# The last four output tiles of an attention layer: eight on-chip additions become accumulating transfers

## The chip, the cores and the metric

The kernel runs on all 8 cores of one Trainium2 chip, one batch element of `x` on each core, with no exchange between cores. Its time is the device time in microseconds of the slowest core. Three runs of the kernel before gave 621.76, 622.13 and 622.50, with a median of 622.13. The profiled execution, from which all rows below come, took 622.12.

## The reference

For each of 8 batch elements, `x` is 2048 tokens by 1024 values, float32. It is normalised (layer norm), and two branches read the result:

```
xn   = layernorm(x)
attn = causal softmax attention(xn), 16 heads of 64, rotary in half of them,
       a distance decay in half of them;  s = attn @ w_o
ffn  = xn @ weight.T + (1/16) * sum_e gate_e * (lora_V_e @ (lora_U_e @ xn))
y    = x + s * silu(ffn)
```

What matters here is the last line: an output tile is the product of two terms, `s` and `silu(ffn)`, plus the residual `x`.

## The kernel before

The tokens lie in 16 tiles of 128 (`y_t[0]` to `y_t[15]`), and in 4 chunks of 512. Attention runs chunk by chunk, in 8 pairs of heads, in 320 steps in all (`STEPS`). A step is a score product on TensorE, an exponential on ScalarE (L676), for steps on the diagonal a mask on GpSimd (L997), and the weighted sum on TensorE (L553). Between the steps TensorE does "units" of other work from a list, `all_units`: projections, gates ("g"), the feed-forward products ("f"), and output projections ("o" for tiles 0 to 11, "w" for tiles 12 to 15). VectorE takes each unit's result out of PSUM in `evict`. The order of every engine is written out by hand in five programs, one for each engine.

Tiles 0 to 11 are finished in the steady part. For tiles 12 to 15 `w_o` has 8 blocks, one for each pair of heads, and the last two pairs are late. So a "w" unit sums only six of the blocks. `evict` multiplies that by the activated feed-forward term (L806) and adds it (L809) to `part_buf`, an SBUF buffer that had been loaded with `x` (L1046). This is a partial result: `x + s' * silu(ffn)` with six of eight blocks. Tile 15 is an exception, since its two "w" units stay in PSUM and are not evicted: its `part_buf` holds plain `x`.

After the last step comes the tail, in the order `FINAL`: tiles 12, 13, 15, 14, each in two halves of 512 columns, so eight products and eight additions of 128x512 float32. TensorE makes the missing two blocks (L587). VectorE multiplies them by the feed-forward term (`final_product`, L898) into `ff_buf`. Then `ff_buf` is added to `part_buf`, five times on GpSimd (L1013, the entries of `FINAL_POOL`) and three times on VectorE (`final_sum`, L906). Each half tile is then stored: SP issues the five of GpSimd (L1078), ScalarE's queue the three of VectorE (L696). SP's last waits (L1080, L1081) hold the kernel until all stores have landed.

Several waits tie the tail together. Matmul group n (0 to 7) of the tail needs a free PSUM bank: groups 2 and 3 wait for product n-2, groups 6 and 7 for product n-4. Groups 4 and onward also wait for the second half of the last pair's normalisation (`normalize_last(1)`, L873 on VectorE), which stands in VectorE's order between products 1 and 2. Product n waits for group n.

Of the kernel before, what the change touches and what calls it, by code (L numbers as in the profile page):

```python
# [153 lines left out]


FINAL = ((12, 0), (12, 1), (13, 0), (13, 1), (15, 0), (15, 1), (14, 0), (14, 1))
FINAL_POOL = ((12, 0), (12, 1), (13, 0), (15, 0), (14, 0))


def all_units():  # L160
# [90 lines left out]
def build():  # L251
# [30 lines left out]
    def sem(name):  # L282
        cm = nc.semaphore(name)
        ctx.append(cm)
        return cm.__enter__()
# [54 lines left out]
    def ff_buf(j):  # L340
        if j < 12:
            return wv_f32[:, (j % 2) * D:(j % 2) * D + D]
        lo = 2048 * (j - 12)
        return QO[:, lo:lo + 2048].bitcast(F32)
# [4 lines left out]
    def part_buf(j):  # L349
        lo = 2048 * (j - 12)  # L350
        return xnT[:, lo:lo + 2048].bitcast(F32)
# [25 lines left out]
    d_res = [sem(f"d_res{k}") for k in range(2)]  # L377
    d_part = [sem(f"d_part{k}") for k in range(4)]
    v_wm = sem("v_wm")
    p_out = sem("p_out")  # L380
    d_st = [sem(f"d_st{k}") for k in range(2)]
    v_const = sem("v_const")
    a_invxi = sem("a_invxi")
# [207 lines left out]
    def scalar_program(scalar):  # L591
# [99 lines left out]
                scalar.activation(gst[:, 3:4], onec[:], AF.Ln, bias=zeroc[:, 0:1], scale=1.0)  # L691
        for half in range(2):
            last_inverse_den(half)
        for n, (i, k) in enumerate(u for u in FINAL if u not in FINAL_POOL):
            scalar.wait_ge(v_out, 24 + n + 1)
            scalar.dma_start(y_t[i][:, 512 * k:512 * k + 512],  # L696
                             part_buf(i)[:, 512 * k:512 * k + 512]).then_inc(d_st[i % 2], 16)

    def vector_program(vector):
        vector.memset(zeroc[:], 0.0)  # L700
# [196 lines left out]
            vector.wait_ge(pe_fin, n + 1)  # L897
            vector.tensor_tensor(u, final_bank(i, k), u, ALU.mult).then_inc(v_fin, 1)  # L898

        def final_sum(n):  # L900
            i, k = FINAL[n]
            u = ff_buf(i)[:, 512 * k:512 * k + 512]
            part = part_buf(i)[:, 512 * k:512 * k + 512]
            vector.wait_ge(v_fin, n + 1)
            vector.wait_ge(d_part[i - 12], 16)
            vector.tensor_tensor(part, u, part, ALU.add).then_inc(v_out, 1)  # L906

        todo = list(all_units())
        statistics(0)
# [42 lines left out]
        normalize_last(1)  # L952
        final_product(2)
        final_product(3)
        final_sum(3)
        final_product(4)
        final_product(5)
        final_sum(5)
        final_product(6)
        final_product(7)  # L960
        final_sum(7)

    def gpsimd_program(gpsimd):
        def load_qk(g):
            for k in range(2):
                lo = 4096 * g + 2048 * k
                gpsimd.dma_start(wqk[:, lo:lo + 2048],
                                 w_qk[:, lo:lo + 2048]).then_inc(d_wqk[2 * g + k], 16)

        gpsimd.wait_ge(v_const, 1)  # L970
        gpsimd.affine_select(ident[:], ident[:], pattern=[[1, 128]], base=0,
                             channel_multiplier=-1, compare_op=ALU.is_equal,
                             fill=0.0).then_inc(p_ident, 1)
        gpsimd.wait_ge(d_x[1], 16)
        gpsimd.dma_start(wqk[:, 0:2048], w_qk[:, 0:2048]).then_inc(d_wqk[0], 16)
        gpsimd.wait_ge(d_x[2], 16)
        gpsimd.dma_start(wqk[:, 2048:4096], w_qk[:, 2048:4096]).then_inc(d_wqk[1], 16)
        gpsimd.wait_ge(d_x[3], 16)
        gpsimd.dma_start(wv[:, 0:4096], w_v[:, 0:4096]).then_inc(d_wv[0], 16)
        for k in range(2):  # L980
            for g in range(1, 3):
                lo = 4096 * g + 2048 * k
                gpsimd.dma_start(wqk[:, lo:lo + 2048],
                                 w_qk[:, lo:lo + 2048]).then_inc(d_wqk[2 * g + k], 16)
        gpsimd.dma_start(wv[:, 4096:8192], w_v[:, 4096:8192]).then_inc(d_wv[1], 16)
        load_qk(3)
        gpsimd.dma_start(wgu[:], w_gu).then_inc(d_wgu, 16)
        gpsimd.dma_start(wvl[:], w_vlT).then_inc(d_wvl, 16)

        loaded = 0  # L990
        for s, (c, p, t) in enumerate(STEPS):
            if t >= 4 * c:
                pre = 128 * t - 512 * c
                blk = P[:, 1024 * (s % NP):1024 * (s % NP) + 1024].rearrange(
                    "p (k q) -> p k q", k=2)[:, :, pre:pre + 128]
                gpsimd.wait_ge(a_exp, s + 1)
                gpsimd.affine_select(blk, blk, pattern=[[0, 2], [1, 128]], base=0,  # L997
                                     channel_multiplier=-1, compare_op=ALU.is_ge,
                                     fill=0.0).then_inc(p_mask, 1)
            if loaded == 0 and UNITS_BY[s] > LAST_LOW:  # L1000
                loaded = 1
                gpsimd.wait_ge(pe_fill, LAST_LOW + 1)
                gpsimd.dma_start(wff, w_ffT).then_inc(d_wff, 16)
            if loaded == 1 and UNITS_BY[s] > LAST_HIGH:
                loaded = 2
                gpsimd.wait_ge(pe_fill, LAST_HIGH + 1)
                gpsimd.dma_start(wo, w_o).then_inc(d_wo, 16)
        for i, k in FINAL_POOL:
            u = ff_buf(i)[:, 512 * k:512 * k + 512]
            part = part_buf(i)[:, 512 * k:512 * k + 512]  # L1010
            gpsimd.wait_ge(v_fin, FINAL.index((i, k)) + 1)
            gpsimd.wait_ge(d_part[i - 12], 16)
            gpsimd.tensor_tensor(part, u, part, ALU.add).then_inc(p_out, 1)  # L1013

    def sync_program(sync):
        def load_x(i):
            sync.dma_start(x_stage(i), x_t[i]).then_inc(d_x[i % 4], 16)

        def transpose_x(i):
            sync.wait_ge(v_xn, i + 1)  # L1020
            lo = (i // 4) * 4096
            dst = xnT[:, lo:lo + 4096].rearrange("p (d n) -> p d n", n=512)
            sync.dma_start(dst[:, :, (i % 4) * 128:(i % 4) * 128 + 128], xn_stage(i),
                           transpose=True).then_inc(d_tr[i], 16)
            if i + 4 < NT:
                load_x(i + 4)

        def load_res(j):
            if j >= 2:
                sync.wait_ge(d_st[j % 2], 32 * (j // 2))  # L1030
            sync.dma_start(res_buf(j), x_t[j]).then_inc(d_res[j % 2], 16)

        def after(kind, i, k):
            if kind in ("q", "k") and pair_is_rope(k):
                ri = rope_index(i, k, kind == "k")
                if ri % 8 == 7 and i + 1 < NC:
                    sync.wait_ge(v_u, ri + 1)
                    sync.wait_ge(v_fill, UNIT_AT[kind, i, k] + 1)
                    sync.dma_start(trig[:], c_trig[:, (i + 1) * 2 * CW:(i + 2) * 2 * CW]).then_inc(d_trig, 16)
            elif kind == "f" and k == 0 and i < 12:  # L1040
                sync.wait_ge(pe_fill, UNIT_AT["v", NT - 1, 1] + 1)
                load_res(i)
                if i == 9:
                    sync.wait_ge(pe_fill, UNIT_AT["f", 7, 1] + 1)
                    for j in range(12, NT):
                        sync.dma_start(part_buf(j), x_t[j]).then_inc(d_part[j - 12], 16)  # L1046
            elif kind == "g":
                sync.wait_ge(v_tg, i + 1)
                if i >= 2:
                    sync.wait_ge(pe_fill, UNIT_AT["f", i - 2, 1] + 1)  # L1050
                sync.dma_start(tgT[:, (i % 2) * ER:(i % 2) * ER + ER],
                               tg[:, (i % 2) * ER:(i % 2) * ER + ER],
                               transpose=True).then_inc(d_tg[i % 2], 16)
            elif kind == "o":
                sync.wait_ge(v_out, 2 * i + k + 1)
                sync.dma_start(y_t[i][:, 512 * k:512 * k + 512],
                               res_buf(i)[:, 512 * k:512 * k + 512]).then_inc(d_st[i % 2], 16)

        todo = list(all_units())
        for i in range(4):  # L1060
            load_x(i)
        sync.wait_ge(d_wv[0], 16)
        for i in range(4, 8):
            sync.wait_ge(v_xn, i - 3)
            load_x(i)
        handled = 0
        for s in range(NSTEP):
            if s in NORM_AT:
                transpose_x(NORM_AT[s])
            while handled < UNITS_BY[s]:  # L1070
                after(*todo[handled])
                handled += 1
        while handled < NUNIT:
            after(*todo[handled])
            handled += 1
        for n, (i, k) in enumerate(FINAL_POOL):
            sync.wait_ge(p_out, n + 1)
            sync.dma_start(y_t[i][:, 512 * k:512 * k + 512],  # L1078
                           part_buf(i)[:, 512 * k:512 * k + 512]).then_inc(d_st[i % 2], 16)
        sync.wait_ge(d_st[0], 16 * NT)  # L1080
        sync.wait_ge(d_st[1], 16 * NT)  # L1081

    with nc.Block() as block:
        block.tensor(tensor_program)
# [27 lines left out]
```

## Time and profile before

| what | value |
|---|---|
| median of 3 runs | 622.13 us (621.76 to 622.50) |
| the profiled execution | 622.12 us |
| its span on the slowest core (core 2) | 620.6 us |
| spans of the 8 cores | 617.2 to 620.6 us |
| busy share of TensorE, VectorE, ScalarE, GpSimd | 90%, 57%, 60%, 11% |
| HBM read, written | 40.03 MB, 8.39 MB |

The page's busy shares are means over the whole span. The span runs from the first to the last instruction of a core, and 1.52 us of the profiled execution's 622.12 lie outside it. The last 17 us, after the last attention step begins to end, look different from the rest. There TensorE has little left, and views of that stretch alone are what counts.

### The profile page before, as it was taken

The page shows a single profiled execution, that of the slowest core. Times are in us where ns is not written, and L with a number is a line of the kernel's source. Part 1 is how long each engine was busy: PE and PEld are TensorE (multiplying, and loading weights), DVE is VectorE, ACT ScalarE, POOL GpSimd, SP SyncE. Part 2 cuts the span into 40 slices and gives each one's busy share as a digit, 9 for nine tenths or more (in the row PEclk, how much of TensorE's full clock was granted, in tenths as well). Part 3 has the DMA queues.
Part 4 walks back from the last instruction along what each step waited for, and adds up shares of the span by engine and source line. Part 5 has one row for each costly group of instructions (what it writes and reads, how often), then busy time and mean ns, then how long its engine had stood idle before and what let it go on. Part 6 is the DMA issues. An engine that isn't in the chain of part 4 may idle for free.

```text
span 620.6 us, 14705 instructions; the slowest of 8 cores (617.2 to 620.6 us)
## 1 busy us (share of the span) xinstructions
PE 556.3 (90%) x5152; PEld 262.5 (42%) x5152; DVE 353.2 (57%) x682; ACT 370.0 (60%) x460; POOL 70.7 (11%) x152
## 2 busy tenths in 40 slices
PE   1887898999999999999989999999999999997793
PEld 0444444444444444444334444444444444443241
DVE  6547878876765433343442246747574846564556
ACT  2212443346777778888868776656665765675450
POOL 2201111111111120110101010010101010101014
PEclk9998999999999999999999999999999999999898
DMA  8999632250100000025052012222222262110003
GB/s 185 166 215 186 145 68 53 52 120 2 35 20 18 18 1 2 3 35 103 2 91 49 1 38 68 75 72 71 71 71 72 71 224 87 39 37 6 0 2 137
DMA packets 27434, 42.01 MB, mean 68 GB/s; under 512 B 16722, under 2 KB 16850, under 8 KB 26852
## 3 DMA queue, kind: packets, MB, share of 16 engines
q1 hardware_dynamic: 24448, 28.84, 16.1%
q0 software_dynamic: 2016, 11.03, 10.9%
q10 hardware_dynamic: 900, 1.21, 0.7%
q8 instruction: 44, 0.72, 0.5%
q14 instruction: 26, 0.21, 0.1%
HBM read 40.03 MB, written 8.39 MB: 78 GB/s over the span
## 4 chain that ended last, share of the span: by engine, by line
PE 70%; DVE 11%; issue 9%; ACT 6%; DMA 2%; DVEq 1%; ACTq 0%; SPq 0%
PE psF L436 39%; PE psO L553 16%; PE psS L527 10%; ACT P L676 5%; PE psS L533 4%; PE psF L437 1%; DMA QO<-x 1%; DVE rot L771 1%; DMA tgT<-tg 1%; DVE oc L852 1%; DVE wv L800 1%; DVE oc L857 1%; DVE VA L750 1%; DVE stats L733 1%; DVE stats L734 1%
## 5 line engine op out<-in xcount | busy, mean ns | idle before, releaser
L676 ACT ACTIVATE P<-psS,biasc 128x1024 bf16<-128x1024 f32 (+1 forms) x320 | 298.1, 981 | 126.9 <-PE psS L527 63.4
L436 PE MATMUL psF<-xnT,wqk 128*64 128x512 bf16 x512 | 127.8, 391 | 6.3 <-DVE QO L781 1.9
L437 PE MATMUL psF<-xnT,wqk 128*64 128x512 bf16 x512 | 128.2, 392 | 0.0
L527 PE MATMUL psS<-QO,KT 64*128 64x512 bf16 (+3 forms) x640 | 103.8, 352 | 18.1 <-ACT P L676 17.0
L997 POOL TENSOR_SCALAR_AFFINE_SELECT P<-P 128x256 bf16<-128x256 bf16 x128 | 55.2, 441 | 512.4 <-ACT P L676 512.1
L553 PE MATMUL psO<-P,VA 128*64 128x512 bf16 (+3 forms) x636 | 111.6, 349 | 0.3 <-DVE oc L851 0.2
L553 PE MATMUL psO<-P,ones 128*64 128x512 bf16 (+3 forms) x636 | 109.8, 349 | 0.6 <-DVE oc L852 0.6
L436 PEld LDWEIGHTS psF<-xnT,wqk 128*64 128x64 bf16 x512 | 51.5, 112 | 66.6 <-issue 31.7
L436 PE MATMUL psF<-wqk,xnT 128*64 128x512 bf16 x256 | 65.2, 381 | 5.8 <-DVE wv L800 3.8
L527 PEld LDWEIGHTS psS<-QO,KT 64*128 64x128 bf16 x640 | 28.1, 93 | 89.3 <-issue 80.8
L437 PE MATMUL psF<-wqk,xnT 128*64 128x512 bf16 x256 | 65.5, 383 | 0.0
L436 PE MATMUL psF<-wv,xnT 128*64 128x512 bf16 x256 | 62.1, 382 | 3.0 <-DVE KT L781 1.8
L437 PE MATMUL psF<-wv,xnT 128*64 128x512 bf16 x256 | 62.2, 382 | 0.0
L436 PE MATMUL psF<-wqk,QO 128*64 128x512 bf16 x244 | 60.8, 386 | 0.5 <-DVE QO L873 0.5
L437 PE MATMUL psF<-wqk,QO 128*64 128x512 bf16 x244 | 60.8, 387 | 0.0
L533 PE MATMUL psS<-ramp,onex 64*128 64x512 bf16 (+3 forms) x320 | 54.9, 349 | 0.0
L786 DVE CAST VA<-psF 128x512 bf16<-128x512 f32 x32 | 22.1, 690 | 56.0 <-PE psF L437 56.0
L771 DVE TENSOR_TENSOR rot<-psF,trig 128x512 bf16<-128x512 f32 x32 | 22.1, 690 | 51.7 <-PE psF L437 51.6
L437 PEld LDWEIGHTS psF<-xnT,wqk 128*64 128x64 bf16 x512 | 51.5, 112 | 0.0
L553 PEld LDWEIGHTS psO<-P,VA 128*64 128x64 bf16 x636 | 37.7, 110 | 28.8 <-issue 1.7
L553 PEld LDWEIGHTS psO<-P,ones 128*64 128x64 bf16 x636 | 37.7, 110 | 28.6 <-issue 1.8
L436 PEld LDWEIGHTS psF<-wqk,xnT 128*64 128x64 bf16 x256 | 25.0, 109 | 34.7 <-issue 17.7
(109 smaller groups left out, 660.2 us busy)
## 6 DMA issues: line engine op xcount, KB each, us to landing
wv<-x SPq DMA_DIRECT2D x12, 512.0 KB, 3.6
y<-wv SPq DMA_DIRECT2D x24, 256.0 KB, 2.4
QO<-x SPq DMA_DIRECT2D x8, 512.0 KB, 7.4
KT<-x SPq DMA_DIRECT2D x8, 512.0 KB, 6.4
wqk<-w_qk POOLq DMA_DIRECT2D x8, 512.0 KB, 22.6
wv<-w_v POOLq DMA_DIRECT2D x2, 1024.0 KB, 25.4
wqk<-w_ffT POOLq DMA_DIRECT2D x1, 2048.0 KB, 15.6
wqk<-w_o POOLq DMA_DIRECT2D x1, 2048.0 KB, 16.1
```

Of the source, the lines that this page charges most:

```text
L436: tensor.matmul(out[0:64, :], weights[:, 0:64], moving, start=start, stop=stop)
L437: return tensor.matmul(out[64:128, :], weights[:, 64:128], moving, start=start, stop=stop)
L527: mm = tensor.matmul(psS[:, lo + pre:lo + 512], KT[rows, kt:kt + 128], QO[rows, q + pre:q + 512], start=True, stop=not decay)
L533: mm = tensor.matmul(psS[:, lo + pre:lo + 512], onex[rows, 128 * (p // 2):128 * (p // 2) + 128], ramp[rows, x + pre:x + 512], start=False, ...
L553: mm = tensor.matmul(home[64 * k:64 * k + 64, 512 * bank + pre:512 * bank + 512], v_weights(t, p, k) if bank == 0 else ones64[:], P[:, lo ...
L676: scalar.activation(dst[:, :, pre:512], src[:, :, pre:512], AF.Exp, bias=biasc[:, 0:1], scale=0.125).then_inc(a_exp, 1)
L733: vector.bn_stats(stats[:, 0:6], xv[:, 0:512])
L734: vector.bn_stats(stats[:, 6:12], xv[:, 512:1024]).then_inc(v_stat, 1)
L750: vector.tensor_scalar(xn_stage(i), xv, mv[:, 0:1], mv[:, 2:3], ALU.subtract, ALU.mult).then_inc(v_xn, 1)
L771: vector.tensor_tensor(u, src, trig[:, CW:2 * CW], ALU.mult).then_inc(v_u, 1)
L786: vector.tensor_copy(VA[:, lo:lo + 512], src).then_inc(v_fill, 1)
L997: gpsimd.affine_select(blk, blk, pattern=[[0, 2], [1, 128]], base=0, channel_multiplier=-1, compare_op=ALU.is_ge, fill=0.0).then_inc(p_mas ...
```

## The change

The eight additions of the tail go. Instead:

- SP stores the partial result of each of the four tiles to the output itself, one store of 512 KB for each tile, at the place of the tile's second "w" unit in SP's order. Tiles 12 to 14 wait for the eviction of that unit, tile 15 for the load of its `x`. All four count on `d_base`.
- GpSimd, after its last mask, waits until all four base stores have landed. Then it waits for each product in turn and issues a transfer of `ff_buf` to the output with `accum_op=ALU.add`: the transfer adds the product to what stands in the output. There are eight, 256 KB each.
- VectorE's three `final_sum` and GpSimd's five additions are gone, and so are the eight plain stores of SP and ScalarE's queue.
- The last waits of SP now cover the stores of tiles 0 to 11 and the eight accumulating transfers.

```diff
-FINAL_POOL = ((12, 0), (12, 1), (13, 0), (15, 0), (14, 0))
...
-        for n, (i, k) in enumerate(u for u in FINAL if u not in FINAL_POOL):
-            scalar.wait_ge(v_out, 24 + n + 1)
-            scalar.dma_start(y_t[i][:, 512 * k:512 * k + 512],
-                             part_buf(i)[:, 512 * k:512 * k + 512]).then_inc(d_st[i % 2], 16)
...
         final_product(3)
-        final_sum(3)
         final_product(4)
         final_product(5)
-        final_sum(5)
         final_product(6)
         final_product(7)
-        final_sum(7)
...
-        for i, k in FINAL_POOL:
-            u = ff_buf(i)[:, 512 * k:512 * k + 512]
-            part = part_buf(i)[:, 512 * k:512 * k + 512]
-            gpsimd.wait_ge(v_fin, FINAL.index((i, k)) + 1)
-            gpsimd.wait_ge(d_part[i - 12], 16)
-            gpsimd.tensor_tensor(part, u, part, ALU.add).then_inc(p_out, 1)
+        gpsimd.wait_ge(d_base, 16 * 4)
+        for n, (i, k) in enumerate(FINAL):
+            gpsimd.wait_ge(v_fin, n + 1)
+            gpsimd.dma_start(y_t[i][:, 512 * k:512 * k + 512],
+                             ff_buf(i)[:, 512 * k:512 * k + 512],
+                             accum_op=ALU.add).then_inc(d_acc, 16)
...
+            elif kind == "w" and k == 1:
+                if i < NT - 1:
+                    sync.wait_ge(v_fill, UNIT_AT["w", i, 1] + 1)
+                else:
+                    sync.wait_ge(d_part[3], 16)
+                sync.dma_start(y_t[i], part_buf(i)).then_inc(d_base, 16)
...
-        for n, (i, k) in enumerate(FINAL_POOL):
-            sync.wait_ge(p_out, n + 1)
-            sync.dma_start(y_t[i][:, 512 * k:512 * k + 512],
-                           part_buf(i)[:, 512 * k:512 * k + 512]).then_inc(d_st[i % 2], 16)
-        sync.wait_ge(d_st[0], 16 * NT)
-        sync.wait_ge(d_st[1], 16 * NT)
+        sync.wait_ge(d_st[0], 16 * (NT - 4))
+        sync.wait_ge(d_st[1], 16 * (NT - 4))
+        sync.wait_ge(d_acc, 16 * len(FINAL))
```

## Rows read from the trace of the kernel before

**Rows 1.** Page head; chain of waits, 590 to 621: start us, us, what.

```profile
span 620.6 us, 14705 instructions; the slowest of 8 cores (617.2 to 620.6 us)
...
608.03 1.26 DVE QO L873
...
612.11 1.28 DVE QO L898 x2
...
614.73 1.29 DVE QO L898 x2
616.18 1.25 DVE xnT L906
```

**Rows 2.** Timeline of VectorE and GpSimd: start us, us, instruction [idle before].

```profile
603.29 0.69 DVE L809 TENSOR_TENSOR xnT<-psF,xnT 128x512 f32<-128x512 f32 x1 [0.17 <-DVE psF L806]
606.84 1.28 DVE L898 TENSOR_TENSOR QO<-psS,QO 128x512 f32<-128x512 f32 x2
608.03 1.25 DVE L873 TENSOR_TENSOR QO<-oc 128x256 bf16<-128x256 f32 x1
609.20 1.27 DVE L898 TENSOR_TENSOR QO<-psS,QO 128x512 f32<-128x512 f32 x2
610.65 1.54 DVE L906 TENSOR_TENSOR xnT<-QO,xnT 128x512 f32<-128x512 f32 x1 [0.17 <-DVE QO L898]
...
607.73 3.91 POOL L1013 TENSOR_TENSOR xnT<-QO,xnT 128x512 f32<-128x512 f32 x3 [4.84 <-DVE QO L898]
```

**Rows 3.** Instructions of L873 (durations in ns) and timeline of TensorE's tail.

```profile
L873 DVE TENSOR_TENSOR QO<-psO,oc x1: 411/411/411, 604.6 to 604.6; 128x256 bf16<-128x256 f32 x1
...
607.66 0.38 PE L436 MATMUL psS<-wqk,QO 128*64 128x512 bf16 x1 [0.74 <-DVE QO L898]
608.26 0.38 PE L436 MATMUL psS<-wqk,QO 128*64 128x512 bf16 x1
608.47 0.38 PE L436 MATMUL psS<-wqk,QO 128*64 128x512 bf16 x1
609.42 0.38 PE L436 MATMUL psF<-wqk,QO 128*64 128x512 bf16 x1 [0.54 <-DVE QO L873]
```

**Rows 4.** Timelines: DMA issues by SP, ScalarE's queue and GpSimd.

```profile
609.08 8.22 SPq L1078 DMA_DIRECT2D y<-xnT  x5
617.51 0.34 ACTq L696 DMA_DIRECT2D y<-xnT  x1
...
9.73 0.72 POOL L975 DMA_DIRECT2D wqk<-w_qk  x1 [5.25 <-DMA QO<-x]
...
13.35 0.53 POOL L979 DMA_DIRECT2D wv<-w_v  x1 [1.89 <-DMA KT<-x]
18.94 0.54 POOL L988 DMA_DIRECT2D wvl<-w_vlT  x1
...
274.34 0.55 POOL L1003 DMA_DIRECT2D wqk<-w_ffT  x1 [9.98 <-PE psF L437]
```

**Rows 5.** DMA rate in 40 slices: first of 609 to 613, second of 274.3 to 278.3.

```profile
GB/s 0 0 0 0 0 0 0 0 0 266 430 389 348 389 369 348 82 0 0 0 0 0 0 246 410 430 328 410 369 348 82 0 0 0 0 184 369 430 410 328
...
GB/s 0 0 0 0 0 0 0 0 0 0 0 0 0 0 0 0 0 0 0 0 0 0 0 0 328 0 492 164 328 655 328 164 164 0 0 0 0 0 0 0
```

**Rows 6.** DMA issues: tiles, KB each, median us to landing; then L696's landing range.

```profile
y<-xnT SPq DMA_DIRECT2D x5, 256.0 KB, 2.0
wv<-x SPq DMA_DIRECT2D x12, 512.0 KB, 3.6
wqk<-w_ffT POOLq DMA_DIRECT2D x1, 2048.0 KB, 15.6
wvl<-w_vlT POOLq DMA_DIRECT2D x1, 256.0 KB, 44.4
...
DMA to landing us min/median/max: 2.2/2.2/2.7
```

**Rows 7.** DMA queue of GpSimd's transfers, 0 to 130 us: packets, MB, share.

```profile
q0 software_dynamic: 1728, 6.83, 33.2%
```

More of the change, by code:

```diff
@@ L379, in build @@
     v_wm = sem("v_wm")
-    p_out = sem("p_out")
+    d_base = sem("d_base")
+    d_acc = sem("d_acc")
     d_st = [sem(f"d_st{k}") for k in range(2)]
@@ L898, in final_product @@
             vector.tensor_tensor(u, final_bank(i, k), u, ALU.mult).then_inc(v_fin, 1)
-        def final_sum(n):
-            i, k = FINAL[n]
-            u = ff_buf(i)[:, 512 * k:512 * k + 512]
-            part = part_buf(i)[:, 512 * k:512 * k + 512]
-            vector.wait_ge(v_fin, n + 1)
-            vector.wait_ge(d_part[i - 12], 16)
-            vector.tensor_tensor(part, u, part, ALU.add).then_inc(v_out, 1)
         todo = list(all_units())
@@ L1007, in gpsimd_program @@
                 gpsimd.dma_start(wo, w_o).then_inc(d_wo, 16)
-        for i, k in FINAL_POOL:
-            u = ff_buf(i)[:, 512 * k:512 * k + 512]
-            part = part_buf(i)[:, 512 * k:512 * k + 512]
-            gpsimd.wait_ge(v_fin, FINAL.index((i, k)) + 1)
-            gpsimd.wait_ge(d_part[i - 12], 16)
-            gpsimd.tensor_tensor(part, u, part, ALU.add).then_inc(p_out, 1)
+        gpsimd.wait_ge(d_base, 16 * 4)
[4 more added lines that the diff above has]
+                             accum_op=ALU.add).then_inc(d_acc, 16)
     def sync_program(sync):
```

## The prediction

> **What bounds the kernel now.** I looked first at the spans of the cores, then at the chain of waits over the last 30 us, then at the timeline of that stretch engine by engine, and last at the DMA views. Over the whole span TensorE is the bound, but the change touches nothing before about 580 us, so only the tail counts. There the chain [rows 1] leaves TensorE: from 608.03 on it is VectorE that ends last, with one short return to TensorE at 609.42 [rows 3]. The chain's last entry is the addition L906, from 616.18 to 617.43. ScalarE's queue issues its store at 617.51 and that lands after at most 2.7 us [rows 4, 6], at 620.2. Another 0.4 us close the span at 620.6.
>
> The reader is to see two things in the timeline [rows 2]. First, work that has one shape has two prices. `normalize_last(0)` took 0.41 us [rows 3], while `normalize_last(1)`, the same size, took 1.25; it ran beside GpSimd's addition, which began at 607.73. The additions L906 took 1.25 to 1.54 us, against 0.69 for L809, an addition of 128x512 float32 with one operand in PSUM. Second, products cost 0.60 us each back to back (606.84 to 608.03 for two), and they are delayed by what stands between them. Product 4 began at 612.11, right at the end of L906, with TensorE long done.
>
> **What the change takes away.** I lay the tail out again from the rows. Products 0 and 1 stay at 606.84 and 607.43, so product 0 is there at about 607.5 and product 1 at 608.1. The normalisation, without GpSimd beside it, runs 608.03 to 608.44. Matmul group 2 ran from 607.66 and group 3 from 608.26 with its second block at 608.47 [rows 3]; blocks follow one another in 0.21 us. Group 4 then starts at about 608.7 instead of 609.42. Product 2 starts at 608.4, product 3 at 609.0, products 4 and 5 at 609.6 and 610.2, with groups 4 and 5 done at 609.3 and 609.75. Groups 6 and 7 wait for products 2 and 3 (done at 609.1 and 609.7) and are ready at 610.2 and 610.5. So products 6 and 7 start at 610.8 and 611.4, and the last product is there at 612.1. Before, products 6 and 7 ended at 616.02, so VectorE gains 3.9 us, and the last addition with its 1.25 us and hand-over is gone too: the last data that can be stored are ready 5.4 us before the 617.51 of now.
>
> **What it adds.** The base stores. Those of tiles 12 and 13 lie in a stretch with almost no transfers; nothing waits for them apart from the wait for all four. Tile 14's can be issued when the eviction L809 that began at 603.29 is over, at 604.0. Tile 15's stands behind it in SP's order though it needs nothing new, so 1 MB starts there. A plain 256 KB store of the tail lands in 2.0 us and its bytes take 0.7 us, slices 9 to 16 of the first strip [rows 5, 6]. Three more such quarters give 604.05 + 2.0 + 2.1 = 608.2; by the 512 KB loads, which land in 3.6 us, it is 604.05 + 3.6 + 1.4 = 609.05. I take 608.6, between them. GpSimd waits for this ahead of its first transfer, and product 0 has then been ready for 1.1 us. So the base stores are not hidden: they hold back the first accumulating transfer by about a microsecond. Behind this wait GpSimd's queue holds only the other seven transfers.
>
> The issues. GpSimd issued ten transfers between 13.35 and 19.48 [rows 4], 0.61 us each. The eight would be issued from 608.6 to 613.5, each later than its product (the eighth at 612.9, its product at 612.1).
>
> The start. For a plain store from SP the issue at 609.08 is followed by bytes at 609.9: 0.8 us. For GpSimd's own transfer of `w_ffT` the issue at 274.34 is followed by bytes only at 276.7, slice 24 of the second strip: 2.35 us [rows 4, 5]. The accumulating transfers are of that queue, so the first bytes move at 608.6 + 2.35 = 610.95. The Trainium skill, page "DMA: Bandwidth & Descriptors", section "Latency and other measured facts", gives about 1 us to the first byte for GpSimd's path and about 0.6 for SP's. The row disagrees by more than a microsecond and I go by the row; by the page the end would come 1.35 us earlier than in my sum.
>
> The pace. No transfer of this trace adds. I bound the time of one of 256 KB from both sides. From below it is a plain store, 0.7 us of bytes. From above it is GpSimd's queue at its most crowded: 6.83 MB [rows 7] moved between the first issue at 9.73 plus the 2.35 of above, 12.1, and 18.94 + 44.4 = 63.3, when `wvl` landed; that is 51.2 us, or 1.97 for each 256 KB (0.262 MB), with SP's loads beside them. Between them is what an addition in the output needs: 256 KB read from SBUF, 256 KB read from the output, 256 KB written. If the engines are bound by what they read, this is twice the plain pace, 1.4 us. The row nearest in kind is `w_ffT`. It is converted on the way, so it reads 512 KB for each 256 KB landed, and it moved eight such pieces between 276.7 and 289.94 less 0.45 for the closing: 12.8 us, 1.6 each [rows 6]. I take 1.4, because half of the reads here come from SBUF, and keep 1.6 for the range. The Trainium skill, page "Collectives: The Full Stack", section "The bandwidth ceiling: the fold count and why AG ≠ RS ≠ AR", says that a reducing transfer runs at half the rate of a copy since it reads two sources (62.28 against 32.35 GB/s). That would be an estimate of 0.7 x 1.93 = 1.35 us and an end 0.4 us earlier; no row of this trace can show it.
>
> The end. From the last bytes to landing it is 0.4 us (bytes of the store issued at 609.08 end at 610.7, it lands at 611.1), and 0.4 to the span's end.
>
> **The sum.** 608.6 + 2.35 + 8 x 1.4 + 0.4 + 0.4 = 622.95, against 620.6: 2.35 us slower. The 1.52 us outside the span stay, so the profiled execution of 622.12 becomes 624.5, which also stands for the median, 622.13. In short, the compute ends 5.4 us earlier, but the eight transfers were overlapped with the compute before, at 0.7 us each, and now stand nearly whole behind it: at 612.1, when compute is over, not even the first has fully moved. With 1.26 and 1.8 us for a transfer, the sum gives 623.4 and 627.7.
>
> **Rivals.** (a) The adding is free: the engines read both operands beside the write at the pace of a plain store, 0.7 us. Then the issue paces them: the last is issued at 608.6 + 7 x 0.61 = 612.9, its bytes begin at 615.2 and end at 615.9, the span ends at 616.7. That is 3.9 us faster, 618.2. For it speaks that in the strip a store leaves the engines idle half of the time [rows 5]; against it, that during its bytes they are full. Faster by over 0.2% is reached as long as a transfer takes under 0.95 us.
>
> (b) Gains and losses cancel: with 0.95 to 1.26 us a transfer, the span ends between 619.4 and 621.8; at 1.1 it ends at 620.55, and the time is 622.1. This is the case where the read of the output partly hides.
>
> (c) The engines do not keep several additions in flight, and each row of 2 KB pays for its own round trip to the output. Each of the 16 engines has 8 rows of a transfer. If a row costs 0.31 us, a transfer takes 2.5 us and the end is 608.6 + 2.35 + 20 + 0.8 = 631.75: 11.2 us slower, 633.3. Even the crowded 1.97 gives 627.5, thus 629.0. For it speaks only that no row here shows a read and a write of one address tied together; against it, that 512 KB loads from HBM land in 3.6 us and hide such trips.
>
> (d) The removed interference was not interference. If `normalize_last(1)` costs 1.25 us by itself, the last product comes at 612.9, which is at the last issue and changes nothing: in my sum the compute is no longer on the path.
>
> **How the numbers follow.** A measurement of this kernel can tell about 0.2%, 1.24 us, from no change. I give the forecast (1.26 to 1.8 us a transfer) 0.37, the free addition (a) 0.24, the tie (b) 0.20, and the slow addition (c, over 1.8) 0.19. Faster is 0.24, same 0.20, slower 0.56. The likeliest case is 624.5 with its own range 623.4 to 627.7. The range for 8 in 10 reaches down to (a) with an earlier start, 617.8, and up to 631, a transfer of 2.2 us.
>
> **What would show each step.** The timeline of VectorE should have eight products with nothing between 2 and 7, a normalisation of 0.41 us, and its last product ending near 612.1. The wait of GpSimd ahead of its first transfer should be released by a DMA, the base store, at 608.2 to 609.1. The issues should be about 0.6 us each. The chain of waits should end in DMA, and the DMA strip should be solid from 611 to the end. The landing times of the eight should grow from the first to the last, if the pace of 1.4 and not the issue is the bound. The forecast is wrong if those landing times are all alike (then the issue paces, case a), or if the busy strip is long with a low rate, as in (c).

## The result, and the profile after

The changed kernel takes 630.45 us (630.24 to 631.49 in 4 runs) against 622.32 for the kernel before (4 runs). The ratio is 1.0132, with a 95% interval of 1.0115 to 1.0150: it is 8.2 us slower. In some executions of any of these kernels the cores of one die show a lower granted clock and the time is some per cent longer; all medians and ratios, here and below, leave those out. The forecast was 624.5, 2.4 us slower. The profiled execution took 630.38, with a span of 628.8 us. Its slowest core is core 7, whose tail begins 0.29 us earlier than that of core 2 before (606.55 against 606.84 for product 0, [rows 2]), so times below can be compared nearly as they stand.

VectorE and GpSimd in the timeline of the kernel after (start us, us, instruction, idle before):

```profile
606.55 1.28 DVE L894 TENSOR_TENSOR QO<-psS,QO 128x512 f32<-128x512 f32 x2
607.74 0.42 DVE L869 TENSOR_TENSOR QO<-oc 128x256 bf16<-128x256 f32 x1
608.10 1.29 DVE L894 TENSOR_TENSOR QO<-psS,QO 128x512 f32<-128x512 f32 x2
609.31 1.28 DVE L894 TENSOR_TENSOR QO<-psF,QO 128x512 f32<-128x512 f32 x2
610.50 1.28 DVE L894 TENSOR_TENSOR QO<-psS,QO 128x512 f32<-128x512 f32 x2
...
610.17 7.09 POOL L997 DMA_DIRECT2D y<-QO  x8 [7.57 <-DVE QO L894]
```

These answer [rows 2]. The normalisation (now L869) fell from 1.25 to 0.42 us, the eight products follow one another without a gap, and the last ends at 611.78. Everything the change promised for the compute happened. But GpSimd issues nothing before 610.17, and from there on 18.6 us pass to the end of the span.

The chain of waits after (start us, us, what), from 604 to 630:

```profile
603.77 0.33 SPq L1045
...
604.22 5.30 DMA y<-xnT
...
609.62 0.53 issue
...
610.17 0.53 POOL y L997
...
613.48 2.90 POOL y L997
616.38 0.88 POOLq L1072
```

Where VectorE stood in [rows 1], there is now the base store of tile 15 (L1045): issued at 604.22, it lands 5.30 us later. Then GpSimd's issues follow. The DMA view of 604 to 629, in 40 slices of 0.625 us, with the queues and landing times of that stretch:

```profile
GB/s 52 400 380 380 393 39 46 26 0 0 0 0 66 131 177 95 52 105 161 170 164 154 180 190 206 197 187 180 170 131 85 161 177 82 59 49 23 3 0 0
...
q0 software_dynamic: 1152, 2.10, 61.7%
q1 hardware_dynamic: 288, 1.05, 10.6%
...
y<-QO POOLq DMA_DIRECT2D x8, 256.0 KB, 10.8
```

The reader sees two humps. The first is the 1 MB of base stores at 380 to 400 GB/s, with a thin trickle behind it (39, 46, 26) that lasts until 609. The second is the eight accumulating transfers, from 611.5 to about 627. It never passes 206 GB/s, it dips to 52 at about 614 and to 85 at about 623, and it runs out slowly. `q0` is the accumulating queue: 61.7% of 16 engines in 25 us is 246.8 us of engine time, or 241 ns for each of the 1024 rows of 2 KB, with the queue's small packets counted in. This is the time that a row's packet takes. Packets can overlap on an engine: from 618 to 622 the share of this queue is 119.8%. For the same 2.10 MB in the kernel before, in an equally long stretch:

```profile
q1 hardware_dynamic: 720, 1.31, 14.1%
q10 hardware_dynamic: 432, 0.79, 8.4%
```

That is 22.5%, 90 us, or 88 ns a row. An added row's packet takes 2.7 times as long as a stored one's.

### The profile page after: what moved, and what is told of

It is laid out like the page before. It is cut to its first block, busy times and chain, and to the rows that moved or that the text cites. A ratio compares the mean times of both kernels' runs of the same rounds, so it can differ in the third digit from the quotient of the medians.

```text
span 628.8 us, 14691 instructions; the slowest of 8 cores (625.0 to 628.8 us)
## 1 busy us (share of the span) xinstructions
PE 554.2 (88%) x5152; PEld 262.3 (42%) x5152; DVE 348.4 (55%) x679; ACT 369.9 (59%) x460; POOL 71.4 (11%) x155
## 4 chain that ended last, share of the span: by engine, by line
PE 65%; DVE 11%; issue 9%; ACT 6%; DMA 5%; POOL 1%; SPq 1%; DVEq 1%; ACTq 0%; POOLq 0%
PE psF L436 36%; PE psO L553 14%; PE psS L527 10%; ACT P L676 5%; PE psS L533 4%; DMA tgT<-tg 3%; DMA QO<-x 1%; DVE oc L853 1%; PE psF L437 1%; DVE rot L767 1%; DMA y<-xnT 1%; DVE wv L796 1%; DVE oc L848 1%; POOL y L997 1%; DVE VA L746 1%
```

## The experiments

Each ratio is to the kernel before, from runs on the same chip; the kernel before had a median of 623.26 beside the first four, 623.03 beside four others (whole-tile transfers, tile 15's store out of the way, three accumulating transfers, sums from PSUM) and 622.96 beside the last three. One per cent is 6.2 us. Two kernels are compared by their ratios, and each ratio's own interval reaches 0.6 to 1.5 us to either side.

### What the addition costs: plain stores in its place

The edit leaves `accum_op` out. Each half tile of the output then holds its last product alone: the partial result under it, with the residual, is overwritten.

```diff
             gpsimd.dma_start(y_t[i][:, 512 * k:512 * k + 512],
-                             ff_buf(i)[:, 512 * k:512 * k + 512],
-                             accum_op=ALU.add).then_inc(d_acc, 16)
+                             ff_buf(i)[:, 512 * k:512 * k + 512]).then_inc(d_acc, 16)
```

> The changed kernel with the eight transfers of GpSimd as plain stores (the residual is left out of the eight half tiles). Theory A, the addition in the transfer sets the pace: a 2 KB packet falls from 178 ns of engine time to the 85 ns of plain ones, the issues (0.89 us each, 610.2 to 617.3) take over, and the time is 620 to 622. Rival B, GpSimd's queue and its descriptors set the pace whatever the transfer does: 628 to 631.

Measured: 622.05, ratio 0.9976 (0.9960 to 0.9992). Theory A holds: the addition in the transfer is worth 1.0132 - 0.9976, about 9.7 us. GpSimd's issue row and the DMA view of 603 to 628:

```profile
610.00 4.30 POOL L997 DMA_DIRECT2D y<-QO  x8 [7.90 <-DVE QO L894]
...
GB/s 0 92 413 380 393 334 46 26 26 7 0 0 0 393 243 380 262 387 262 308 406 413 302 0 0 0 0 0 0 0 0 0 0 0 0 0 0 0 0 0
...
q0 software_dynamic: 640, 2.10, 24.3%
```

The same 2.10 MB take 6 us in place of 15.5, and 95 ns a row. The issue is cheaper too: 4.30 us for eight, against 7.09. So GpSimd spends 0.54 us on a plain transfer and 0.89 on an adding one.

### What GpSimd's queue costs: plain stores from SP

Here too the half tiles end with the last product alone.

```diff
-        gpsimd.wait_ge(d_base, 16 * 4)
-        for n, (i, k) in enumerate(FINAL):
...
+        sync.wait_ge(d_base, 16 * 4)
+        for n, (i, k) in enumerate(FINAL):
+            sync.wait_ge(v_fin, n + 1)
+            sync.dma_start(y_t[i][:, 512 * k:512 * k + 512],
+                           ff_buf(i)[:, 512 * k:512 * k + 512]).then_inc(d_acc, 16)
```

> The changed kernel with the eight transfers as plain stores issued by SP behind the same wait for the base stores (the residual is left out of the eight half tiles). It shows what the changed order of the tail is worth if storing costs what it cost before. With 0.7 us for 256 KB from 610 on, the last lands at about 616.3 and the time is 617.5 to 619. Against x1_plain_pool it prices GpSimd's queue: theory A says 2 to 3 us of later start and slower issue; rival B says 10 or more.

Measured: 620.50, ratio 0.9959 (0.9943 to 0.9975), 2.6 us under the kernel before. I had expected 617.5 to 619, and 2 to 3 us for GpSimd's queue. Against the first experiment the queue is worth about 1 us, and the two intervals overlap; 10 us or more for it, the rival, are excluded. What this tells is a bound: with all additions gone for nothing, the changed order wins under 3 us, because it has a new wait in place of the old one. SP's issues begin at 610.31, when the base stores have landed, and the eight stores then come as one block.

```profile
610.31 4.75 SPq L1065 DMA_DIRECT2D y<-QO  x8
```

### Where the second read comes from: accumulating into SBUF

```diff
-            gpsimd.dma_start(y_t[i][:, 512 * k:512 * k + 512],
+            gpsimd.dma_start(part_buf(i)[:, 512 * k:512 * k + 512],
```

The last products then do not reach the output.

> The changed kernel with the eight accumulating transfers aimed at the partial results in SBUF instead of at the output (the last products do not reach the output). Theory A, in the form that the cost is the second read wherever it comes from: packets of 178 ns again, pace 1.4 to 2.0 us for 256 KB, time 628 to 631. Rival C, the cost is the round trip to the output in HBM: the packets that take over 500 ns are gone, and the time falls to 625 to 627 (steady pace of 1.4 us throughout) or lower.

Measured: 627.47, ratio 1.0076 (1.0052 to 1.0101). The block of eight in the DMA view of 603 to 628 (this core's tail begins 2.1 us later than in the kernel after, product 0 at 608.60):

```profile
GB/s 0 0 0 0 0 72 393 413 380 334 52 33 26 13 0 0 0 39 203 170 151 184 190 184 167 174 190 187 184 180 197 180 193 197 187 164 36 0 0 0
...
q0 software_dynamic: 1152, 2.10, 50.1%
```

From 614.0 to 625.5 the strip is flat: no dip, no long tail, 1.43 us for 256 KB and 196 ns a row. This is the pace of the forecast, 1.4, to within 3%. In the records of single packets of this core none of the 1024 rows takes over 500 ns (the longest takes 304), as rival C of this experiment said, but the median is 191 ns and not the 86 of a plain row. So rival C is right for a part and theory A for the rest. An addition halves the rate even where both operands lie in SBUF; that costs 1.0076 - 0.9976, about 6.2 of the 9.7 us. That it is the second read which does it is the likely reason, and no run separates it from the adding itself. The output as the place of the second read and of the write adds 1.0132 - 1.0076, about 3.5 us.

### Start-up or price: four transfers only

```diff
-        for n, (i, k) in enumerate(FINAL):
+        for n, (i, k) in enumerate(FINAL[:4]):
```

Tiles 15 and 14 then lack the last products.

> The changed kernel with only the first four of the eight accumulating transfers (tiles 15 and 14 lack the last products). It splits the 16 us of the transfers into a fixed part and a part for each. If every transfer costs the mean 1.98 us, the time is 622.5. If the steady 1.4 us is the true price of one more and the rest is start-up and straggling at the end, it is 624.9.

Measured: 623.41, ratio 1.0002 (0.9988 to 1.0017). Four transfers more cost 1.0132 - 1.0002, 8.1 us, thus 2.0 us each, or 1.7 to 2.4 with both intervals. The ratio applied to the 622.32 above gives 622.4, the first of the two expectations. That is the mean over the block and not 1.4, so there is no large fixed start-up: the last four transfers lose as much as the first four. The strip of the kernel after shows where, in its two dips, at 614 and at 623. The row price says the same (30.7% of 16 engines in 25 us for 512 rows is 240 ns).

```profile
q0 software_dynamic: 576, 1.05, 30.7%
```

### Bigger pieces: four transfers of a whole tile

```diff
-        for n, (i, k) in enumerate(FINAL):
...
+        for n in range(1, 8, 2):
+            i = FINAL[n][0]
+            gpsimd.wait_ge(v_fin, n + 1)
+            gpsimd.dma_start(y_t[i], ff_buf(i), accum_op=ALU.add).then_inc(d_acc, 16)
```

> The changed kernel with four accumulating transfers of a whole tile (rows of 4 KB) in place of eight of half a tile (rows of 2 KB). If the cost is per byte read, the pace stays and the time is 629.5 to 631. If each row pays a round trip to the output, or each transfer a fixed cost, half as many rows and transfers take 2 to 4 us off: 626 to 628.5.

Measured: 628.49, ratio 1.0095 (1.0075 to 1.0115): 2.3 us under the changed kernel, the low end of what a price for each row or each transfer would give, and the two intervals just touch. The engine time is 53.4% of 16 engines in 25 us, 209 ns for each 2 KB against 241. So part of the cost goes with the number of pieces. Which of the two, rows or transfers, this run does not separate.

### Base stores: tile 15's out of the way, and a wait for each tile

First edit: tile 15's base store goes out ahead of tile 12's. Second: in addition each transfer waits for its own tile's base store alone.

```diff
+                if i == 12:
+                    sync.wait_ge(d_part[3], 16)
+                    sync.dma_start(y_t[15], part_buf(15)).then_inc(d_base, 16)
...
-        gpsimd.wait_ge(d_base, 16 * 4)
         for n, (i, k) in enumerate(FINAL):
+            gpsimd.wait_ge(d_base[i - 12], 16)
```

> The changed kernel with tile 15's base store moved ahead of tile 12's in SP's order, so that only 512 KB start at 604 and not 1 MB. Theory A says that the eight accumulating transfers are one solid block behind the base stores, so what the last base store gives up (1.4 us of bytes, landing at about 608.1 instead of 609.5) comes off the end: 629. A rival says that the block waits for the products or for the output's own pace, and the time stays at 630.4.

Measured: 629.10, ratio 1.0101 (1.0078 to 1.0124), 1.9 us under the changed kernel, with intervals that overlap. GpSimd's first issue moved from 610.17 to 608.71. Of this, 0.4 us is the earlier tail of this core (product 0 at 606.15); against product 0 the issue came 1.1 us earlier.

```profile
608.71 7.11 POOL L997 DMA_DIRECT2D y<-QO  x8 [6.50 <-DVE QO L894]
```

> The changed kernel in its most favourable form: each accumulating transfer waits only for its own tile's base store, and tile 15's base store goes out with tile 12's. The first transfer is issued at 608.1 in place of 610.2 and the block of eight moves with it: 628 to 628.5, still 5 us over the kernel before. If the stalls of the block come from the base stores' own traffic just ahead of it, it gets longer by as much as it starts earlier: 629.5 to 630.5.

Measured: 628.63 (four runs, 626.73 to 629.23), ratio 1.0078 (1.0056 to 1.0100), 3.4 us under the changed kernel, with intervals that do not overlap, and still 4.9 over the kernel before. The first issue comes 1.28 us after the start of product 0, as soon as that is ready, against 3.62 in the kernel after. So 2.3 us of waiting are gone, and no less came off the end, as far as four runs can tell. From the first issue to the end of the span it is 18.0 and 18.1 us in these two kernels, against 18.6. The block does not get longer when it starts earlier: the base stores stand ahead of it on the path. And in the most favourable order run here the change stays a loss.

### A few transfers beside the compute

Tile 12 and the first half of tile 13 go by accumulating transfers, with base stores long landed. VectorE does the other five sums; GpSimd adds nothing.

```diff
+        gpsimd.wait_ge(d_base, 32)
+        for n in range(NACC):
+            i, k = FINAL[n]
+            gpsimd.wait_ge(v_fin, n + 1)
+            gpsimd.dma_start(y_t[i][:, 512 * k:512 * k + 512],
+                             ff_buf(i)[:, 512 * k:512 * k + 512],
+                             accum_op=ALU.add).then_inc(d_acc, 16)
...
         final_product(4)
+        final_sum(3)
         final_product(5)
+        final_sum(4)
```

> The kernel before with only the first three half tiles by accumulating transfers, whose base stores (tile 12 and half of tile 13) land long before, and the other five sums on VectorE; GpSimd adds nothing. The three transfers start at 607.6 and by the half with four of them land by 616; VectorE ends its last sum at about 615.3 and the last store lands by 618. Theory A (a price of 2 us for each transfer and 1.4 us to start, payable beside the compute): 619.5 to 620.5. The rival, that accumulating transfers delay the plain stores beside them, gives 621.5 or more.

Measured: 622.43, ratio 0.9994 (0.9981 to 1.0008): no change, where I had expected 619.5 to 620.5. VectorE did its part: its last sum ends at 615.68, against 617.43 [rows 1], though this core's tail began 0.6 us later. The rival was right, as the landing times show:

```profile
614.39 1.29 DVE L908 TENSOR_TENSOR xnT<-QO,xnT 128x512 f32<-128x512 f32 x2
...
y<-QO POOLq DMA_DIRECT2D x3, 256.0 KB, 6.5
y<-xnT ACTq DMA_DIRECT2D x3, 256.0 KB, 5.3
y<-xnT SPq DMA_DIRECT2D x2, 256.0 KB, 4.2
```

Plain stores that landed in 2.0 to 2.2 us [rows 6] now take 4.2 and 5.3. It is not that they come closer together: four and four plain stores in an equally fast tail, without accumulating ones, land in 2.2 and 2.6 us (the last experiment below). What VectorE saved, the stores lost again. The first line above bears on the next section: with GpSimd adding nothing, a sum with both operands in SBUF takes 0.68 to 0.69 us (all five of L908).

### Was it interference that went away, and can it be had without the change?

Three kernels without any accumulating transfer. The first edit alone: GpSimd waits for the last normalisation before it adds.

```diff
+        gpsimd.wait_ge(v_last, 2)
         for i, k in FINAL_POOL:
```

> The kernel before with one edit: GpSimd's first addition waits for the last normalisation. It splits the gain of y2_psum_sums (2.0 to 2.4 us) in two. If the normalisation's 0.84 us of waiting is worth its length, the time is 0.5 to 1 us under the kernel before; if GpSimd's later start is passed on through VectorE's own two-operand sums, which still meet GpSimd's, the time is within 0.5 us of before.

Measured: 621.68, ratio 0.9979 (0.9969 to 0.9989), 1.3 us under the kernel before (0.7 to 1.9 by the interval), which fits the 0.84 us that the normalisation gave back. Its three sums still meet GpSimd's additions, and either engine may be the one that is held up:

```profile
609.59 0.69 DVE L906 TENSOR_TENSOR xnT<-QO,xnT 128x512 f32<-128x512 f32 x1 [0.17 <-DVE QO L898]
...
611.65 1.52 DVE L906 TENSOR_TENSOR xnT<-QO,xnT 128x512 f32<-128x512 f32 x1 [0.17 <-DVE QO L898]
```

The first of them keeps its 0.69 us, and there it is GpSimd's addition beside it, begun at 609.7, that takes 1.72 us in place of 1.27. The second kernel adds this: the product that VectorE sums itself stays in PSUM, so the sum has one operand in SBUF and one in PSUM.

```diff
-            vector.tensor_tensor(u, final_bank(i, k), u, ALU.mult).then_inc(v_fin, 1)
+            dst = u if (i, k) in FINAL_POOL else final_bank(i, k)
+            vector.tensor_tensor(dst, final_bank(i, k), u, ALU.mult).then_inc(v_fin, 1)
...
-            vector.tensor_tensor(part, u, part, ALU.add).then_inc(v_out, 1)
+            vector.tensor_tensor(part, final_bank(i, k), part, ALU.add).then_inc(v_out, 1)
```

TensorE's group 7 then waits for sum 3, whose bank it takes.

> The kernel before, without any accumulating transfer, with two edits: VectorE's three products of the pairs it sums itself stay in PSUM, so that these sums read one operand from SBUF, and GpSimd's first addition waits for the last normalisation. If VectorE's 1.25 us instructions were interference with GpSimd, they fall to 0.41 (normalisation) and 0.69 (sums), and the last store is issued 2.5 to 3 us earlier: 619.5 to 620.5. If they are the instructions' own price, nothing is won: 622 to 623.5.

Measured: 620.63, ratio 0.9968 (0.9955 to 0.9981). It beats both kernels: 2.0 us under the one before, about 10 under the changed one. Of the 2.0 us, 1.3 are the wait's; the 0.7 us that the PSUM operands add is inside the intervals. Its timeline:

```profile
607.89 0.41 DVE L875 TENSOR_TENSOR QO<-oc 128x256 bf16<-128x256 f32 x1
...
611.79 0.69 DVE L909 TENSOR_TENSOR xnT<-psF,xnT 128x512 f32<-128x512 f32 x1 [0.17 <-DVE psF L901]
...
613.86 0.69 DVE L909 TENSOR_TENSOR xnT<-psS,xnT 128x512 f32<-128x512 f32 x1 [0.17 <-DVE psS L901]
608.57 6.16 POOL L1017 TENSOR_TENSOR xnT<-QO,xnT 128x512 f32<-128x512 f32 x5 [5.83 <-DVE QO L875]
```

The sums take 0.69 us beside a GpSimd that is busy without a break from 608.57 to 614.73, where the same sums took 1.25 to 1.54 [rows 1, 2] with both operands in SBUF. That a PSUM operand is merely quicker is excluded by the kernel with three accumulating transfers, where both operands lay in SBUF, GpSimd added nothing, and the sum took 0.69 us at most. So it is interference, and it is between GpSimd and those VectorE instructions that take two operands from SBUF. The Trainium skill, page "SBUF — State Buffer", section "Who interferes with whom", says that a VectorE instruction with two SBUF inputs contends with a GpSimd instruction that reads SBUF, and that one with at most one SBUF input, outside the 2-port modes, does not; the traces agree, 1.25 against 0.69 us.

The third kernel gives each engine four additions, and puts another instruction between each product and its own sum on VectorE, which fills the 0.17 us gaps.

```diff
-FINAL_POOL = ((12, 0), (12, 1), (13, 0), (15, 0), (14, 0))
+FINAL_POOL = ((12, 0), (12, 1), (13, 0), (15, 0))
...
```

> y2_psum_sums with four additions on each engine in place of five and three, and with another instruction between each product and its own sum on VectorE, which takes away the 0.17 us gaps. The last addition ends at about 614.3 on either engine against 614.7: 0.3 to 0.5 us under y2_psum_sums, 620.3.

Measured: 621.06, ratio 0.9967 (0.9953 to 0.9980), the same as with five and three, where I had expected 0.3 to 0.5 us less. In the profiled executions the last addition ends 7.64 us after the start of product 0, against 8.04 with five and three. So the compute did end 0.4 us earlier, which is less than these intervals can show.

## Why the prediction was right or wrong

The direction and the order of the steps were right: the compute ends earlier and the eight transfers stand nearly whole behind it. The measured time lies in the stated range, near its upper end, but outside the likeliest case's own range of 623.4 to 627.7, and the loss is 8.2 us and not 2.4. The measured pace, 1.94 us a transfer, belongs to rival (c), "over 1.8", which had 0.19. It is almost the 1.97 of the crowded queue, which the prediction had worked out to 629.0. The sign that the prediction had named against itself is there too: a long busy strip at a low rate. Step by step, for the slowest core:

- **The shorter compute** was right. The last product was put at 612.1 and came at 611.78, with the tail 0.29 earlier. The normalisation came at 0.42, as put. Rival (d) is out.
- **The base stores** were rightly put on the path, but landed at 609.52 and not at 608.6. I had priced the second one by 0.7 us for each 256 KB; behind the bulk, which ends at about 607, a trickle of 26 to 46 GB/s ran for 2 us. The 0.65 us from the landing to GpSimd's first issue was not in the sum at all. The two edits to the base stores confirm the step: 1.9 and 3.4 us came off the end, the first inside the noise and the second clear of it.
- **The issues** were put at 0.61 us each, from converting transfers, and take 0.89. They were not the bound: the eight were issued in 7.09 us, and their bytes took 15.5.
- **The start** was put at 2.35 us after the issue, from `w_ffT` [rows 4, 5]. The first bytes came at 611.5, 1.35 us after 610.17. Here the row was the wrong one: it moved 16 KB rows and converted them. The Trainium skill, page "DMA: Bandwidth & Descriptors", section "Latency and other measured facts", which gives about 1 us, was nearer than my row. With the two delays above, the bytes begin 0.55 us after the 610.95 of the sum.
- **The pace** is the step that failed: 1.4 us for a transfer was the term, 1.94 is what it measured (15.5 us for eight, from the strip; 2.0 by the runs with four and with eight). This is 4.3 of the 5.85 us by which the span of 628.8 passed the forecast 622.95. The size taken, twice the plain price, is right for an addition into SBUF: 1.43 us, measured. What it left out is what the output itself adds to an addition. I had taken rival (c), a round trip for each row, as all or nothing, at 0.31 us a row. In truth some rows wait and most do not. In the records of single packets of the kernel after, the median 2 KB row took 178 ns, one in twenty over 540 ns and one in a hundred over 1.1 us. The slow rows come in stretches, and these are the dips of the strip: 18 of the 74 rows that began 10 to 11 us after the first byte took over 400 ns, none of the 96 that began 7 to 8 us after it. Between the dips the block ran at the forecast's pace: 154 to 206 GB/s from 617 to 622, 1.4 us for 256 KB.
- **The end** from the last bytes (627.0) to the span's end was 1.8 us in place of 0.8. The last transfer landed at 627.6, and 1.2 us passed from there to the end, in place of 0.4. Most of it is SP's very last wait, behind all landings, in the kernel after and in the kernel before:

```profile
SPq L1072 <- PEq L1072: 1.0, 1, 1.0
...
SPq L1083 <- PEq L1083: 0.2, 1, 0.2
```

It is 0.9 to 1.0 us in every kernel here whose last transfers are GpSimd's, also with plain stores and with additions into SBUF, and 0.2 us in all the others, with SP's plain stores too. So 0.8 us of the 8.2 belong to GpSimd's queue and not to the addition, and most of the 1 us between the first two experiments is this. Why the wait is longer is not shown.

In sum, 0.55 + 4.3 + 1.0 make the 5.85 us. Rival (a), the free addition, is refuted by the first experiment in another sense than I had put it: even a free addition gives not 3.9 us but 1.5 us from GpSimd's queue, and 2.6 from SP's. I had left the base stores' wait too cheap there as well.

Why the output costs more than SBUF stays open. Candidates are the row's own round trip to HBM and the traffic of the other cores, all eight of which run the same tail. Tile-sized transfers took 2.3 us off, which fits the first; that the slow rows come in stretches fits a cost that every row pays alike less well. No run here has one core add alone, so the second was not tried.

## What to carry to other kernels

An accumulating transfer is no free addition. Here its packets took 2.2 times as long as a plain store's when it added into SBUF, and 2.7 times when it added into the output. It needs a base store that has landed first, and plain stores beside it landed later. At the end of a kernel, where stores are the last thing, moving work from idle compute engines to the DMA engines lengthens what nothing can hide. Before moving an addition away because it seems slow, compare its duration with the same shape elsewhere in the trace: here the slowness was two engines in each other's way, and one wait and PSUM operands together won 2 us.

## What the runs showed of the hardware

- Rows of 2 KB cost 88 ns of packet time when stored, 95 ns when stored from GpSimd's queue (in packets of two rows), 196 ns when added into SBUF and 241 ns when added into the output. The Trainium skill, page "Collectives: The Full Stack", section "The bandwidth ceiling: the fold count and why AG ≠ RS ≠ AR", puts an adding transfer at half the rate of a copy because it reads twice. The addition into SBUF agrees (196 against 95 ns); that into the output is beyond it.
- GpSimd spends 0.89 us to issue an adding transfer of 128 rows, of 2 KB or of 4 KB (7.09 us for eight, 3.56 for four), and 0.54 us for a plain one.
- Two stores of 512 KB issued back to back, on all cores at once, do not land like one long store: the bulk goes at 380 to 400 GB/s, and the last rows trickle for 2 us more (5.3 us to landing). One such store alone, in the two kernels that moved tile 15's, landed in 4.5 to 4.7 us.
- The kernel's last wait, after all landings, took 0.9 to 1.0 us where GpSimd's transfers were the last and 0.2 us where those of SP or ScalarE's queue were.
